# A two-block recurrent transformer kernel: front units, contexts and rotary passes placed anew, and the first norm shared among the engines

## The diff under test

Only the q and k units after the front (12, 13, 18, 19) stay in `COPIED`; units 6 and 7 are read by VectorE from PSUM. For those that stay, the cosine product, the sine product and the sum come in three slots in place of two, each one slot's work. The turned context is taken two slots earlier on TensorE (`ctx_in`), in the slot in which ScalarE copies it; that copy comes ahead of the slot's exponential, and VectorE divides one slot later. The deal of projection parts follows from `ctx_in`. In the first norm, VectorE adds the epsilon in place of GpSimd, the last of four row tiles is centred and scaled by ScalarE in two passes, and the tile of ones is set in three pieces, that of TensorE's warming products first.

```diff
-COPIED = [u for u in sorted(QK_OF) if u >= FILL]
+COPIED = [u for u in sorted(QK_OF) if u >= FILL + IN_FRONT // KC]
...
 def rope_slot(u):
-    return unit_slot(u) - (u == Q_UNIT[1])
+    return unit_slot(u) + (1 if u in COPIED else -1 if u == Q_UNIT[1] else 0)
...
 def ctx_in(s):
     g, x = divmod(s - PV_FIRST, PARTS)
-    return g if 0 <= g < GROUPS and x == 3 else None
+    return g if 0 <= g < GROUPS and x == len(PV_VISITS) else None
...
 @block.gpsimd
-            nc.gpsimd.memset(V[:, :, :], 1.0).then_inc(ones_set, 1)
+            nc.gpsimd.memset(V[:, 0, 0:P], 1.0).then_inc(ones_set, 1)
+            nc.gpsimd.memset(V[:, 0, P:], 1.0).then_inc(ones_set, 1)
+            nc.gpsimd.memset(V[:, 1:, :], 1.0).then_inc(ones_set, 1)
...
-                pool.wait_ge(mv_ready, 2 * x + 2)
-                nc.gpsimd.tensor_scalar(var_eps0[:, pair], mean_var[:, pair, 1], EPS, 1.0, ALU.add, ALU.mult).then_inc(eps_added, 1)
                 pool.wait_ge(eps_added, x + 1)
                 nc.gpsimd.tensor_tensor(rstd[:, pair], var_eps0[:, pair], half[:, 0:2], ALU.pow).then_inc(rstd_ready, 1)
...
 @block.scalar
+            act.wait_ge(mean_ready, 1)
+            nc.scalar.activation(xn_first[:, NT - 1, :], X[:, NT - 1, :], ACT.Identity, bias=mean_neg[:, :]).then_inc(last_centred, 1)
+            split_hi(0)
+            act.wait_ge(last_centred, 1)
+            act.wait_ge(rstd_ready, 2)
+            nc.scalar.activation(xn_first[:, NT - 1, :], xn_first[:, NT - 1, :], ACT.Copy, scale=rstd[:, NT - 1:NT]).then_inc(last_scaled, 1)
+            split_hi(1)
...
                 for s in range(SLOTS):
+                    if pv_copied_in(s) is not None:
+                        ...
+                        nc.scalar.activation(ctx_sums[:, :], ctx_ps[:, :], ACT.Copy).then_inc(ctx_copied, 1)
                     if prob_in(s):
...
                         nc.scalar.activation(probs_T[g % 2][x][:, :, :], scoreT_ps[:, :, :], ACT.Exp, scale=0.25).then_inc(probs_ready, 1)
-                    if pv_copied_in(s) is not None:
...
 @block.vector
             for t in range(NT):
                 first_stats(t)
-            for t in range(NT):
+                if t % 2:
+                    pair = slice(t - 1, t + 1)
+                    dve.wait_ge(mv_ready, t + 1)
+                    nc.vector.tensor_scalar(var_eps0[:, pair], mean_var[:, pair, 1], EPS, None, ALU.add).then_inc(eps_added, 1)
+            nc.vector.tensor_scalar(mean_neg[:, :], mean_var[:, NT - 1, 0:1], -1.0, None, ALU.mult).then_inc(mean_ready, 1)
+            for t in range(NT - 1):
                 first_rows(t)
...
                 for u in units_after(0):
                     if u in QK_OF:
-                        rope_times(b, u)
+                        rope_first(b, u)
                         rope_second(b, u)
                 for s in range(SLOTS):
                     if score_in(s):
                         row_maxima(b, s)
-                    if ctx_in(s) is not None:
-                        g = ctx_in(s)
+                    if ctx_in(s - 1) is not None:
+                        g = ctx_in(s - 1)
...
-                    for u in units_after(s - 2) if s > 2 else ():
-                        if u in QK_OF:
+                    for u in units_after(s - 3):
+                        if u in COPIED:
                             rope_second(b, u)
-                    for u in units_after(s - 1) if s > 1 else ():
-                        if u in QK_OF:
-                            rope_times(b, u)
+                    for u in units_after(s - 2):
+                        if u in COPIED:
+                            sin_times(b, u)
+                    for u in units_after(s - 1):
+                        if u in COPIED:
+                            cos_times(b, u)
```

More of the change, by code:

```diff
@@ L125, in read_in @@
 def read_in(s):
-    return next((g for g in range(1, GROUPS) if (1 if g == 1 else max(PARTS * g - 5, unit_slot(K_UNIT[g // 2]) + 7)) == s), None)
+    return next((g for g in range(1, GROUPS) if (1 if g == 1 else max(PARTS * g - 5, rope_slot(K_UNIT[g // 2]) + 7)) == s), None)
 def down_in(s):
@@ L402, in program @@
     rinv = sb("rinv", [P, 16], f32)
+    mean_neg = sb("mean_neg", [P, 1], f32)
     assert BASE + at[0] <= nc.sbuf_usable_end, at[0]
@@ L498, in program @@
     eps_added = sem("eps_added")
+    mean_ready = sem("mean_ready")
+    last_centred = sem("last_centred")
+    last_scaled = sem("last_scaled")
     rstd_ready = sem("rstd_ready")
@@ L904, in _ @@
                     if b == 0 and u == 0:
-                        pool.wait_ge(xn_ready, NT)
+                        pool.wait_ge(xn_ready, NT - 1)
                     split(u0 + u)
@@ L1047, in norm_turn @@
             def norm_turn(k, chunks=range(KC)):
-                pe.wait_ge(xn_ready, NT * (k + 1))
+                pe.wait_ge(xn_ready, NT * (k + 1) - 1)
                 for kc in chunks:
@@ L1079, in _ @@
             for t in range(NT):
-                pe.wait_ge(xn_ready, t + 1)
+                pe.wait_ge(*((xn_ready, t + 1) if t < NT - 1 else (last_scaled, 1)))
                 for kc in range(KC):
@@ L1383, in ffn_tanh @@
                     nc.scalar.activation(gate_tanh[:, :], proj_ps[job(u) % 2][:, :], ACT.Tanh, scale=0.5).then_inc(tanh_ready, 1)
-            for u in range(2):
-                split_hi(u)
+            act.wait_ge(mean_ready, 1)
[5 more added lines that the diff above has]
+            split_hi(1)
             norm_hi(0)
@@ L1398, in _ @@
                     split_hi(UNITS * b + u)
-                act.wait_ge(ones_set, 2 + b)
+                act.wait_ge(ones_set, 4 + b)
                 for i in range(NT):
@@ L1408, in _ @@
                 for s in range(SLOTS):
+                    if pv_copied_in(s) is not None:
+                        g = pv_copied_in(s)
+                        act.wait_ge(pv_done, GROUPS * b + g + 1)
+                        if g:
+                            act.wait_ge(turned, use(b, ("ctx", g - 1)) + 1)
+                        nc.scalar.activation(ctx_sums[:, :], ctx_ps[:, :], ACT.Copy).then_inc(ctx_copied, 1)
                     if prob_in(s):
@@ L1426, in _ @@
                             ffn_tanh(b, u)
-                        else:
+                        elif u in COPIED:
                             rope_copy(b, u)
@@ L1563, in norm_stats @@
                 if k:
-                    dve.wait_ge(xn_ready, NT * k)
+                    dve.wait_ge(xn_ready, NT * k - 1)
                 for t in range(NT):
@@ L1624, in rope_first, with cos_times, sin_times @@
                                                op0=ALU.add, op1=ALU.mult).then_inc(proj_free, 1)
-            def rope_times(b, u):
-                (t, c), r = QK_OF[u], rope_job(b, u)
+            def cos_times(b, u):
+                t = QK_OF[u][0]
                 dve.wait_ge(*released(b, u))
                 nc.vector.tensor_tensor(by_cos[t][:, :], by_cos[t][:, :], rope_cos[:, :], ALU.mult).then_inc(cos_ready, 1)
+            def sin_times(b, u):
+                t = QK_OF[u][0]
+                dve.wait_ge(*released(b, u))
                 nc.vector.tensor_tensor(by_sin[t][:, :], by_sin[t][:, :], rope_sin[:, :], ALU.mult).then_inc(sin_half, 1)
```

## What the kernel has to compute

```python
x = hidden_states                                  # (2, 512, 512) float32
xn = _layernorm(x, axis=-1)                        # (x - mean) / sqrt(var + 1e-5)
s = attn0(xn)      # 32 heads of 16: qkv, rotary on q and k, causal softmax, output product
g = _silu(ffn0(xn))                                # W_down(silu(gate) * up)
x = x + s * g
xn = _layernorm(x, axis=-1)
s = attn1(xn)      # width 64, 4 layers: scan over the sequence and a small MLP
g = _silu(ffn1(xn))                                # ternary weights
x = x + s * g

def _rope(x, cos, sin):
    x1, x2 = jnp.split(x, 2, axis=-1)
    return jnp.concatenate([x1 * cos - x2 * sin, x2 * cos + x1 * sin], axis=-1)
```

## Baseline

| | |
|---|---|
| time, median of 3 runs | 623.9 us (622.19 to 624.15) |
| time of the profiled execution | 623.5 us |
| its span | 621.5 us |
| mean granted TensorE clock | 0.991 |
| TensorE (PE) busy | 596.5 us, 96% |
| VectorE (DVE) busy | 386.8 us, 62% |
| ScalarE (ACT) busy | 297.8 us, 48% |
| GpSimd (POOL) busy | 391.2 us, 63% |

### Its profile

The page is one execution under the profiler, slowest core; times in us unless marked ns, Lnnn a source line. Parts: engine busy times, 40 slices in busy tenths (PEclk is TensorE's granted clock), DMA queues, the critical chain, the costliest instruction groups (busy, mean ns, idle before and its releaser), DMA issues. The chain is left out here.

```text
span 621.5 us, 9856 instructions
## 1 busy us (share of the span) xinstructions
PE 596.5 (96%) x3368; PEld 426.3 (69%) x3368; DVE 386.8 (62%) x908; ACT 297.8 (48%) x460; POOL 391.2 (63%) x598
## 2 busy tenths in 40 slices
PE   6989998999999999899989999999999999999996
PEld 5866665666678888575646666788887666767664
DVE  5966868667326588877776673276986261516257
ACT  3644757656644624266765567345122344232432
POOL 6886956656435578768566554357988495831364
PEclk9999999999999999899989999999999999999999
DMA  8797676663423337567575664844510000000002
GB/s 294 240 304 222 175 231 172 177 165 108 138 69 83 87 101 221 174 173 224 159 221 168 177 170 138 323 129 158 183 55 1 0 2 1 0 1 1 0 35 102
DMA packets 60369, 83.63 MB, mean 135 GB/s; under 512 B 17936, under 2 KB 26768, under 8 KB 60320
## 3 DMA queue, kind: packets, MB, share of 16 engines
q1 hardware_dynamic: 57968, 75.02, 41.0%
q10 hardware_dynamic: 2352, 8.00, 3.3%
HBM read 65.17 MB, written 26.99 MB: 148 GB/s over the span
## 5 line engine op out<-in xcount | busy, mean ns | idle before, releaser
L821 POOL TENSOR_TENSOR w_lo<-raw,w_hi 128x512 fp32r<-128x512 f32 x98 | 134.9, 1382 | 64.6 <-ACT w_hi L1374 59.0
L1555 DVE CUSTOM_DVE_ANT_0 score_ps<-score_ps,causal 128x512 f32<-128x512 f32 (+3 forms) x256 | 118.7, 520 | 56.3 <-PE score_ps L1034 55.9
L1417 ACT ACTIVATE probs_T<-scoreT_ps 128x1024 f32<-128x1024 f32 x80 | 82.2, 1027 | 55.0 <-PE scoreT_ps L1043 54.1
L1004 PE MATMUL proj_ps<-xn_hi,w_hi 128*128 128x512 f32 x224 | 98.1, 438 | 2.6 <-ACT by_sin L1352 1.2
L1006 PE MATMUL proj_ps<-xn_lo,w_hi 128*128 128x512 f32 x224 | 89.5, 400 | 0.0
L1005 PE MATMUL proj_ps<-xn_hi,w_lo 128*128 128x512 f32 x224 | 89.4, 399 | 0.0
L1004 PEld LDWEIGHTS proj_ps<-xn_hi,w_hi 128*128 128x128 f32 x224 | 42.5, 190 | 29.5 <-issue 16.9
L852 POOL TENSOR_SCALAR_AFFINE_SELECT probs_T<-probs_T 128x256 f32<-128x256 f32 x128 | 54.0, 444 | 13.7 <-ACT probs_T L1417 13.5
L979 POOL TENSOR_TENSOR hsL<-hidden_T,hsH 128x256 fp32r<-128x256 f32 x44 | 38.1, 884 | 26.6 <-ACT hsH L1495 26.1
L1333 ACT ACTIVATE q_st<-one_turn_ps 2x512 fp32r<-2x512 f32 x64 | 37.5, 586 | 27.5 <-PE one_turn_ps L1020 27.1
L1006 PEld LDWEIGHTS proj_ps<-xn_lo,w_hi 128*128 128x128 f32 x224 | 42.7, 190 | 10.2
(11 more groups left out here) (314 smaller groups left out, 1363.0 us busy)
## 6 DMA issues: line engine op xcount, KB each, us to landing
raw<-w SPq DMA_DIRECT2D x98, 256.0 KB, 2.8
rows<-rows_hi SPq DMA_DIRECT2D x32, 256.0 KB, 3.6
arranged<-tern SPq DMA_DIRECT2D x96, 85.0 KB
q_st<-rows SPq DMA_DIRECT2D x32, 200.0 KB
k_st<-rows SPq DMA_DIRECT2D x32, 200.0 KB
rows<-rows_lo SPq DMA_DIRECT2D x16, 256.0 KB, 4.2
gate_w<-arranged ACTq DMA_DIRECT2D x4, 704.0 KB, 7.2
up_w<-arranged ACTq DMA_DIRECT2D x4, 704.0 KB, 8.2
```

The source lines that it names most:

```text
L821: nc.gpsimd.tensor_tensor(w_lo[n % SPLIT][:, :], raw[n % RAW][:, :], F32(w_hi[n % SPLIT][:, :]), ALU.subtract).then_inc(unit_ready, 1)
L1004: nc.tensor.matmul(acc, lh, rh, start=first, stop=False)
L1417: nc.scalar.activation(probs_T[g % 2][x][:, :, :], scoreT_ps[:, :, :], ACT.Exp, scale=0.25).then_inc(probs_ready, 1)
L1555: m = nc.vector.tensor_tensor_reduce(out=block, in0=block, in1=causal[:, S - w:], scale=1.0, scalar=-3e38, op0=ALU.add, op1=ALU.max, accum ...
```

## On the chip

New time over old: 0.9845, so faster.

| | before | after |
|---|---|---|
| time, median of 6 runs | 624.0 us (622.19 to 625.28) | 614.3 us (612.88 to 615.78) |
| time of the profiled execution | 623.5 us | 614.46 us |
| its span | 621.5 us | 612.5 us |
| TensorE busy | 596.5 us, 96% | 594.0 us, 97% |

The ratio of after to before is 0.9845, with a 95% interval of 0.9824 to 0.9867: faster by some 9.7 us.

The account below looks back on a forecast made before the run. TensorE, busy 96% of the span, was taken to bound the kernel. Waits 8.5 + clock 3 + first norm 0.8 - new waits 1 = 11.3 us off 623.9, or 612.6 us, range 608 to 618.5.

Parts of the forecast that it names:

- this step: Front rotary units 6 and 7 read from PSUM: VectorE through by about 39 us, both front waits (2.3 and 2.4 us) go.
- 8.5 us of waits that go: TensorE's attention slots: both front waits, most of the other 4 us for row maxima and of 1.5 us for the bank.
- The term for new waits: Attention slots: 1 us set against the gain, as the contexts' turn now follows its copy in the same slot.
- The clock term: TensorE after long waits: low granted clock costs 1.7 and 1.0 us; with the waits between, an estimated 3 us returns.
- The step on the first norm: Kernel start: two engines share the last two norm rows, which ended at 9.44 us; worth about 0.8 us.
- the gap before the first turns: Kernel start: warming products begin some 3 us sooner but may leave a gap before the first turns; given nothing.
- its way to the slower side: Half clock through first turns, plus waits of about 0.5 us in most of sixteen groups: near 627 us; chance slower 0.03.

## Afterwards

### Why the prediction was right, and where it missed

It had 612.6 us in a range of 608 to 618.5 us; 614.3 us were measured. The direction and the main mechanism were right. Several terms of its sum were not, and they came near the result together because their errors partly cancel.

The main cause of the outcome is that VectorE no longer ends the two front rotary units late. With units 6 and 7 alone read from PSUM, and nothing else of the change, the kernel took 616.7 us beside 622.8 us before it: over three fifths of the gain. With only these two units put back in the changed kernel it took 620.9 us, and TensorE's waits of 2.5 and 2.4 us for the first row maxima were back. The prediction named this step, and it was confirmed at its size: 2.3 and 2.45 us of waits, and by difference 1.4 and 1.2 us of lower clock behind them. It had VectorE through by about 39 us. That is the 38.95 us of the run with these units alone; in the changed kernel it is 41.0 us, as VectorE begins on them 1.3 us later there, at 33.87 us, and its passes take 0.8 us longer.

Why they were late is in the main the copies. Before, ScalarE copied each unit out of PSUM in three instructions, 2.1 us in all for the first, and only then could VectorE begin. With the two units read from PSUM, VectorE began at 32.59 us and not at 34.51 us. Its passes over both units also became shorter, from 7.1 to 6.4 us, but in the changed kernel they took 7.15 us in the first sequence, as long as before; one sum of two inputs in SBUF took 1.49 us there and 0.73 us in that run. No run separated the copies from the passes.

Single durations go with what a pass reads. Before, VectorE's product with the sine, both inputs in SBUF, took from 682 to 1,778 ns in its twelve executions; the two that read PSUM and SBUF in its place, on half the partitions each, took 743 to 756 ns in every execution of after. The slow one at 316.64 us, of 1.77 us, ended 0.5 us after a GpSimd subtraction of 1.60 us, begun at 316.27 us, had ended. The Trainium skill, SBUF — State Buffer, Who interferes with whom, says that a VectorE instruction with two inputs in SBUF contends with a GpSimd instruction that reads SBUF, and that one with at most one such input, outside VectorE's 2-port modes, does not. These durations agree with that; no run here varied GpSimd's part alone.

The prediction counted 8.5 us of waits that go: the two of the front, and 3.8 of the other 5.5 us, which were for row maxima (4.0 us) and for the bank that holds maxima and contexts (1.5 us). All 10.3 us went, so this term was 1.8 us too low. It gave those behind the front to both the split of the passes and the moved contexts. The moved contexts alone remove them: with the front units and the moved contexts but the passes together, no wait for row maxima was left, and the kernel took 613.9 us. The split of the passes alone does not: with the front units and the split passes, 3.0 of the 4.0 us were left, in two waits of 1.25 us and two shorter ones. That kernel still took 613.7 us, as the wait for the bank fell from 1.5 to 0.5 us and the half clock behind the later wait, worth 1.5 us, was gone. With all three it took 614.0 us. So each part is worth some 3 us beside the front units, and the second brought nothing more in time.

The term for new waits was mis-sized: 1 us was set, and 5.0 us came. The changed kernel waits 2.7 us in eight places for the contexts' division, 1.1 us for masked probabilities, 0.9 us more than before for exponentials, 0.4 us for a front unit's sine product and 0.5 us ahead of the next norm's turns, less 0.3 us for w_lo and 0.3 us for a gate's product that went. The estimate had looked at the turn that follows its copy in the same slot, where nothing waits; the wait is one slot later, where the next turn of maxima needs the same bank and VectorE divides only after its row maxima.

The clock term, 3 us, was too low for what came back and left out what was lost. Behind both fronts and behind the wait at 320 us the clock is back at 1.00: about 1.4, 1.2 and 1.5 us, 4 us together. In the run that split the passes, the clock alone explains about half of the 3.0 us.

From the first score product on, these terms give 10.3 us of waits and 4 us of clock less 5.0 us of new waits, 9.3 us; the traces show 10.5 us. The 1.2 us between them are not explained.

The step on the first norm failed. It was to bring 0.8 us, and the gap before the first turns was given nothing. In the trace of after, the last row of the norm ends at 9.48 us, against 9.44 us before. Counted from the end of the row statistics (7.32 and 6.85 us), sharing the rows shortened them from 2.59 to 2.16 us, by 0.4 us. The first product of the projections still starts 0.7 us earlier, at 11.71 us against 12.41, but the first score product is 1.5 us later: the warming ends at 5.7 us, TensorE has no work until 8.18 us, and it runs at a granted clock of 0.50 to 0.54 from 9.5 to 16 us. The Trainium skill, TensorE: Matmul & The Clock Gate, What's actually happening, says that the array goes to half clock by default and after idleness, and that activity releases it. The trace agrees in that the clock fell behind the gap and rose again while TensorE worked; but it fell only 1.5 us after the work had begun again. The prediction had this as its way to the slower side.

What the low clock cost did not show in the time of the kernel. With the warming late and the clock at 1.00 it took 613.8 us, within 0.5 us of the changed kernel: the product of v started 1.6 us earlier, but the stacks of q and k, which are written to memory and read back, came only at 39.08 us. TensorE waited 1.26 us for them, and 1.16 us for the next ones. In that run the request for the first stacks went out at 31.62 us, in the changed kernel at 29.93 us, each in one queue with loads of weights that wait for GpSimd. In the changed kernel itself TensorE did not wait for the stacks: there, as before, the first score product follows the first product of v by 19.77 us. With the first norm wholly as before, beside all other parts, the kernel took 614.0 us, and TensorE waited 1.20 us for the stacks. So this part of the change, gain and loss together, is worth nothing that was measured. What sets the stacks' time was not isolated; DMA was at 0.86 to 0.91 of its engines between 25 and 40 us in all these traces.

### What to carry to other kernels

Where a fast engine waits for a helper, look at what stands ahead of the awaited instruction in the helper's own order: first at what the helper itself waits for (here 2.1 us of copies), then at its longest executions, not the mean. The cure can be worth more than the wait: here 3.7 us for waits of 2.3 and 2.45 us, with the low clock behind them. Before two cures for one loss are both built, try each alone: here each gave some 3 us, and the second cost as much as it gave. Work that is brought forward may only wait for something else: here 1.6 us gained at the product of v ended in waits of 1.26 and 1.16 us for data from memory.

### What the runs showed that was not expected

A wait of the same length does not always lower the clock, though the prediction took it to follow each long wait. In the kernel before, behind 1.78 us at 107 us in the first sequence the granted clock stayed at 1.00 (108 to 114 us), behind 1.77 us at 320 us in the second it was 0.50 for 3 us. In the changed kernel with only the two front units copied by ScalarE again, 2.50 us at 45 us left it at 1.00 while 2.44 us at 256 us was followed by 3 us at 0.50. That kernel's ten runs spread over 5 us (616.58 to 621.65), those of the kernel with the front units from PSUM and the contexts moved, which has no such wait, over 0.9 us (4 runs). That the one comes from the other was not shown.

The granted clock of the records is not all of the rate, either. In the changed kernel with the two front units copied again it reads 1.00 from 12 to 16 us; yet six products are counted between 14 and 16 us, as many as in the changed kernel at 0.50, and ten in the kernel before:

```profile
14.00:16.00 2.00, 2.00 (x6) 1.00 1.10 379
```

So a stretch is best judged by the durations of its products as well: 0.63 us there and in the changed kernel, 0.39 us in the kernel before.
